# Softmax sums of a self attention: which operand of the matmul is the ones, and which engine adds

## The diff under test

The sums' matmuls now have a block of ones and zeros, 32 columns wide, as weights, and the added probabilities stream past it 128 columns at a time. The four query tiles write to four groups of 32 PSUM partitions, and the heads of a pair to either half of each group. The inverses are therefore a tile of 128x128 instead of 128x8, in two buffers, and are spread by matmuls whose weights are one column of the identity, repeated 64 times. VectorE's addition is removed; GpSimd adds chunk 0 to 1, then 2, then 3, for the first seven pairs. The last pair gets no additions: its four chunks stream past the ones and accumulate in PSUM bank 0, its spread inverses go to bank 1, and the order of the closing steps is another. `half_ones` holds ones in columns 16 to 31 of 48, and zeros elsewhere.

```diff
                                         QSTACK[rows, s, a.first(c):SEQ], start=True, stop=True)
                 last.then_inc(m_scoresT, 1)
 
+            def sum_rows(k, src, start, stop):
+                for e in range(2):
+                    for t in range(QT):
+                        last = T.matmul(PSUM[t * LANE:(t + 1) * LANE, k, 0:P], half_ones[:, 16 - 16 * e:48 - 16 * e],
+                                        src(e)[:, t * P:(t + 1) * P], start=start and e == 0, stop=stop and e == 1)
+                return last
+
             def sums(s):
 
-                pe.wait_ge(m_acc, b * PAIRS + s + 1)
-                pe.wait_ge(m_rows, a.stacks(b, min(s + 3, PAIRS)))
-                if s:
-                    pe.wait_ge(m_norm, b * PAIRS + s)
-                for t in range(QT):
-                    for e in range(2):
-                        at = e * SEQ + t * P
-                        last = T.matmul(PSUM[:, 7, 2 * t + e:2 * t + e + 1], acc01[s % 2][:, at:at + P], ones_col[:, :],
-                                        start=True, stop=True)
+                if s == PAIRS - 1:
+                    for c in range(QT):
+                        last = sum_rows(0, lambda e: a.probsT(s, c)[:, e, :], c == 0, c == QT - 1)
+                else:
+                    pe.wait_ge(m_acc, b * (PAIRS - 1) + s + 1)
+                    pe.wait_ge(m_rows, a.stacks(b, min(s + 3, PAIRS)))
+                    if s:
+                        pe.wait_ge(m_norm, b * PAIRS + s)
+                    last = sum_rows(7, lambda e: acc[s % 2][:, e * SEQ:(e + 1) * SEQ], True, True)
                 last.then_inc(m_sums, 1)
 
             def spread(s):
...
                 pe.wait_ge(m_rows, a.stacks(b, min(s + 4, PAIRS)))
                 for t in range(QT):
                     for e in range(2):
-                        last = T.matmul(PSUM[e * VD:(e + 1) * VD, 7, t * P:(t + 1) * P],
-                                        inv[:, 2 * t + e:2 * t + e + 1].to_broadcast([P, VD]), ident[:, :], start=True, stop=True)
+                        at = t * LANE + 16 * e
+                        last = T.matmul(PSUM[e * VD:(e + 1) * VD, 1 if s == PAIRS - 1 else 7, t * P:(t + 1) * P],
+                                        ident[:, at:at + 1].to_broadcast([P, VD]), inv_pair[s % 2], start=True, stop=True)
                 last.then_inc(m_spread, 1)
 
             def tile(n):
...
                 if s:
                     sums(s - 1)
             value(PAIRS - 1, 3)
+            pe.wait_ge(m_max, a.tiles(b, a.units * PAIRS))
+            sums(PAIRS - 1)
             spread(PAIRS - 2)
             finish(0, 6)
-            sums(PAIRS - 1)
-            finish(6, 1)
             spread(PAIRS - 1)
-            finish(7, 1)
+            finish(6, 2)
 
         def paired_scalar(act, b, a, values=None):
             A = nc.scalar
...
                     elif k >= 7:
                         act.wait_ge(m_values, a.groups(b, (k - 7) // 4 + 1))
                         if i < 3:
-                            act.wait_ge(m_acc, b * PAIRS + s - 1)
+                            act.wait_ge(m_acc, b * (PAIRS - 1) + s - 1)
                         else:
-                            act.wait_ge(m_acc01, b * PAIRS + s)
+                            act.wait_ge(m_acc01, b * (PAIRS - 1) + s)
                     probs, at = a.unit_probsT(s, i), a.scoresT_bank(k)
                     A.activation(probs, PSUM[:, at:at + 2, 0:probs.shape[2]], ACT.Exp).then_inc(m_exp, 1)
                     if i == 0 and s and not a.causal:
...
 
             def invert(s):
                 dve.wait_ge(m_sums, b * PAIRS + s + 1)
-                Vv.reciprocal(inv, PSUM[:, 7, 0:2 * QT]).then_inc(m_inv, 1)
+                k = 0 if s == PAIRS - 1 else 7
+                Vv.reciprocal(inv_pair[s % 2], PSUM[:, k, 0:P]).then_inc(m_inv, 1)
 
             def normalise(s):
                 dve.wait_ge(m_outs, a.groups(b, s + 1))
                 dve.wait_ge(m_spread, b * PAIRS + s + 1)
-                Vv.tensor_tensor(OT[:, s, :], OT[:, s, :], bank(7), ALU.mult).then_inc(m_norm, 1)
+                Vv.tensor_tensor(OT[:, s, :], OT[:, s, :], bank(1 if s == PAIRS - 1 else 7), ALU.mult).then_inc(m_norm, 1)
 
             def tile(n):
                 if n < a.units * PAIRS:
                     maxima(n)
                     if n % a.units == a.units - 1:
                         split_maxima(n // a.units)
-
-            def add23(s):
-                dve.wait_ge(m_exp, a.tiles(b, 4 * s + 4))
-                if s:
-                    dve.wait_ge(m_acc, b * PAIRS + s)
-                Vv.tensor_tensor(acc23.rearrange("p (e q) -> p e q", e=2), a.probsT(s, 2), a.probsT(s, 3), ALU.add)\
-                    .then_inc(m_acc23, 1)
 
             n = {"v": iter(range(8)), "t": iter(range(7))}
             for step in a.opening:
...
             for s in range(PAIRS):
                 ahead = 4 * s + 7
                 tile(ahead)
-                if s:
-                    add23(s - 1)
                 tile(ahead + 1)
                 tile(ahead + 2)
                 if s >= 2:
...
                 tile(ahead + 3)
                 if s:
                     invert(s - 1)
-            add23(PAIRS - 1)
+            invert(PAIRS - 1)
             normalise(PAIRS - 2)
-            invert(PAIRS - 1)
             normalise(PAIRS - 1)
 
         def paired_pool(pool, b, a):
             g = nc.gpsimd
 
-            for s in range(PAIRS):
+            for s in range(PAIRS - 1):
                 pool.wait_ge(m_exp, a.tiles(b, 4 * s + 2))
                 if s >= 2:
                     pool.wait_ge(m_sums, b * PAIRS + s - 1)
-                g.tensor_tensor(acc01[s % 2].rearrange("p (e q) -> p e q", e=2), a.probsT(s, 0), a.probsT(s, 1), ALU.add)\
-                    .then_inc(m_acc01, 1)
-                pool.drain()
-                pool.wait_ge(m_acc23, b * PAIRS + s + 1)
-                g.tensor_tensor(acc01[s % 2], acc01[s % 2], acc23, ALU.add).then_inc(m_acc, 1)
+                total = acc[s % 2].rearrange("p (e q) -> p e q", e=2)
+                g.tensor_tensor(total, a.probsT(s, 0), a.probsT(s, 1), ALU.add).then_inc(m_acc01, 1)
+                for c in (2, 3):
+                    pool.wait_ge(m_exp, a.tiles(b, 4 * s + c + 1))
+                    pool.drain()
+                    last = g.tensor_tensor(total, total, a.probsT(s, c), ALU.add)
+                last.then_inc(m_acc, 1)
             pool.drain()
 
 
...
-        acc01 = [QXA[:, 0:1024], PB[:, :, :].rearrange("p r n -> p (r n)")[:, 0:1024]]
+        acc = [QXA[:, 0:1024], QXA[:, 1024:2048]]
...
-        acc23 = QXA[:, 1024:2048]
         inv = rinv[:, :, :].rearrange("p a b -> p (a b)")
+        inv_pair = [PB[:, i, 0:P] for i in range(2)]
...
+            g.memset(half_ones[:, :], 0.0)
...
+            g.memset(half_ones[:, 16:32], 1.0)
```

More of the change, by code:

```diff
@@ L125, in decoder_kernel @@
         ones_col = sb("ones_col", [P, 1])
+        half_ones = sb("half_ones", [P, 48])
         tri_turn = sb("tri_turn", [P, 4 * PAIRS])
@@ L270, in decoder_kernel @@
         s_xi, s_xsp, s_xn = (sem("x1_" + n) for n in ("sums_inverted", "spread", "values_normalised"))
-        (m_parts, m_picked, m_stacked, m_scores, m_max, m_split, m_turned, m_rows, m_scoresT, m_exp, m_acc01, m_acc23,
+        (m_parts, m_picked, m_stacked, m_scores, m_max, m_split, m_turned, m_rows, m_scoresT, m_exp, m_acc01,
          m_acc, m_sums, m_inv, m_spread, m_norm, m_values, m_outs) = (sem("m_" + w) for w in (
             "parts", "picked", "stacked", "scores", "max", "max_split", "max_turned", "max_rows", "scores_T",
-            "exp", "sum01", "sum23", "sum0123", "sums", "inverted", "spread", "normalised", "values", "values_copied"))
+            "exp", "sum01", "sum0123", "sums", "inverted", "spread", "normalised", "values", "values_copied"))
         m_tri = sem("m_triangle_cleared")
```

## The program it belongs to

```python
cp = leaky_relu(einsum('btd,cd->btc', representations, Wc) + bc)
q = cp[..., :128].reshape(B, T, 16, 8)
k = cp[..., 128:256].reshape(B, T, 16, 8)
v = cp[..., 256:].reshape(B, T, 16, 64)
scores = einsum('bqhd,bkhd->bhqk', q, k) / SCALE
attn = softmax(scores, axis=-1)
out = einsum('bhqk,bkhd->bqhd', attn, v).reshape(B, T, 1024)
proj = leaky_relu(einsum('btv,dv->btd', out, Wo) + bo)
return representations + proj
```

## The kernel as it stood

| | |
|---|---|
| time, median of 3 | 2182.66 us |
| lowest and highest of the 3 | 2180.61 and 7277.3 us |
| profiled execution, its own time | 2181.97 us |
| its span in the trace | 2180.2 us |
| PE (TensorE matmuls) busy | 1857.0 us, 85% |
| DVE (VectorE) busy | 1041.6 us, 48% |
| ACT (ScalarE) busy | 888.6 us, 41% |
| POOL (GpSimd) busy | 466.5 us, 21% |
| share of the chain that ended last: PE, DVE, ACT, POOL | 64%, 8%, 6%, 5% |
| mean granted TensorE clock | 0.919 |

### Profiler output for the unedited kernel

How to read it: one execution, slowest core, us unless ns; L and a number is a source line. 1 busy time by engine, 2 the same in 40 slices (tenths; PEclk the granted TensorE clock), 3 DMA queues, 4 the chain that set the end, 5 groups by cost and what they waited for, 6 DMA issues and landing times.

```text
span 2180.2 us, 26879 instructions
## 1 busy us (share of the span) xinstructions
PE 1857.0 (85%) x10313; PEld 1082.0 (50%) x10313; DVE 1041.6 (48%) x2106; ACT 888.6 (41%) x1422; POOL 466.5 (21%) x555
## 2 busy tenths in 40 slices
PE   3598898977989888879898897898988978989788
PEld 2354544634455555544555565345544743555556
DVE  5575475544643353456333534463335255533442
ACT  2222222223535453345353633452635425535343
POOL 2475275300340021004200300042003001500020
PEclk8799999978999999989999998799999988999999
DMA  7000000000000000000000000000000000000000
GB/s 195 1 1 0 0 0 0 1 0 0 1 1 0 1 1 1 6 0 1 1 1 1 1 1 5 0 1 1 1 1 1 1 6 0 1 1 1 1 1 6
DMA packets 18259, 13.26 MB, mean 6 GB/s; under 512 B 7643, under 2 KB 14783, under 8 KB 18143
## 3 DMA queue, kind: packets, MB, share of 16 engines
q1 hardware_dynamic: 17951, 11.65, 1.9%
q10 hardware_dynamic: 192, 0.02, 0.0%
HBM read 10.55 MB, written 1.05 MB: 5 GB/s over the span
## 4 chain that ended last, share of the span: by engine, by line
PE 64%; issue 10%; DVE 8%; ACT 6%; POOL 5%; POOLq 5%; DVEq 1%; DMA 0%; SPq 0%; ACTq 0%
PE PSUM L1252 6%; PE PSUM L1418 5%; PE PSUM L1410 5%; PE PSUM L1296 5%; PE PSUM L421 4%; PE PSUM L1320 3%; PE PSUM L377 3%; PE PSUM L434 3%; POOLq L860 2%; PE PSUM L1383 2%; PE PSUM L1306 2%; POOLq L858 2%; POOL OTA L862 2%; POOL OTA L857 2%; PE PSUM L399 2%
## 5 line engine op out<-in xcount | busy, mean ns | idle before, releaser
L568 DVE TENSOR_REDUCE negmax<-PSUM 128x2 f32<-128x1024 f32 (+3 forms) x256 | 257.6, 1021 | 111.4 <-PE PSUM L383 63.4
L550 ACT ACTIVATE PTA<-PSUM 128x1024 f32<-128x1024 f32 (+1 forms) x224 | 214.0, 962 | 127.8 <-PE PSUM L421 120.5
L233 POOL TENSOR_TENSOR rstd<-var,neg_half 128x4 f32<-128x4 f32 (+1 forms) x33 | 33.5, 1015 | 973.8 <-DVE var L223 920.3
L2004 DVE TENSOR_REDUCE nmax<-PSUM 128x1 f32<-128x589 f32 x128 | 98.7, 771 | 176.9 <-PE PSUM L1297 176.9
L1252 PE MATMUL PSUM<-PTA,VA 128*64 128x512 f32 x512 | 145.7, 647 | 4.7 <-ACT OTA L529 2.2
L1665 ACT ACTIVATE PTA<-PSUM,V 128x512 f32<-128x512 f32 x128 | 87.8, 687 | 132.6 <-PE PSUM L1410 129.6
L1296 PE MATMUL PSUM<-KMA,QXA 128*128 128x512 f32 x256 | 136.5, 615 | 5.7 <-ACT VA L1624 3.1
L421 PE MATMUL PSUM<-QSTACK,KSTACK 64*128 64x512 f32 (+3 forms) x512 | 111.2, 454 | 21.8 <-ACT PTA L550 7.5
L1410 PE MATMUL PSUM<-YT,W 128*128 128x512 f32 x256 | 123.5, 631 | 0.0
L1418 PEld LDWEIGHTS PSUM<-W,PTA 128*128 128x128 f32 x1024 | 118.2, 192 | 9.9 <-issue 9.9
L1418 PE MATMUL PSUM<-W,PTA 128*128 128x128 f32 x1024 | 119.7, 275 | 0.0
(11 more groups left out here) (412 smaller groups left out, 3772.2 us busy)
## 6 DMA issues: line engine op xcount, KB each, us to landing
W<-in_L_ffn_W_dram SPq DMA_DIRECT2D x1, 2048.0 KB
out_dram<-X SPq DMA_DIRECT2D x4, 256.0 KB, 2.3
PTA<-in_L_attn_Wc_dram SPq DMA_DIRECT2D x1, 640.0 KB
PTA<-in_L_attn_Wo_dram SPq DMA_DIRECT2D x1, 512.0 KB
Wkv<-in_L_xattn_Wkv_dram SPq DMA_DIRECT2D x1, 512.0 KB
KMA<-in_L_attn_ttt_proj_dram SPq DMA_DIRECT2D x1, 256.0 KB
QXA<-in_L_ffn_w_up_dram SPq DMA_DIRECT2D x1, 256.0 KB
QXA<-in_L_ffn_w_down_dram SPq DMA_DIRECT2D x1, 256.0 KB
```

Of the source, the lines that this page charges most:

```text
L550: A.activation(probs, PSUM[:, at:at + 2, 0:probs.shape[2]], ACT.Exp).then_inc(m_exp, 1)
L568: last = Vv.tensor_reduce(negmax[:, s % 2, t, :], PSUM[:, k:k + 2, at:at + a.width(t)], AX.X, ALU.max, negate=True)
L2004: Vv.tensor_reduce(nmax[:, 0, i % 3:i % 3 + 1], PSF[:, at:at + XK], AX.X, ALU.max, negate=True).then_inc(s_max, 1)
```

## On the chip

Run time went down by 1.6%.

The kernel after takes 2149.61 us, median of 10 runs (2143.97 to 2155.56), against 2181.65 us for the kernel before in the same comparison. The ratio is 0.9843, with an interval of 0.9812 to 0.9874: faster, by 32 us at the medians, which is 1.5% and so within 2%. Times far above the others, such as 7277.3 us, were left out of the ratio.

The account below looks back on a forecast made before the run. The prediction took TensorE to set the pace of the self attention's pairs, with the sums in its line. Four rows saving 9.2 us in pairs and 0.9 in closing steps take 40 us from 2182.66: 2142 us, range 2133 to 2156.

Parts of the forecast that it names:

- What bounds the pairs: Self attention, 16 heads as 8 pairs per batch row: TensorE sets the pace, 10.22 us a pair, sums 1.88 us of it.
- GpSimd's three additions: Self attention pairs: three additions of 2.36 us, 7.1 us a pair, still fit a pair of about 8.9 us.
- The price of the new sums: Self attention pairs: sums fall from 1.88 to about 0.57 us, saving 1.31 us in each of 7 pairs, 9.2 a row.
- Why they are cheap: Sums in the pairs: ones become 32-column weights and 128 columns stream in four column tiles, about 0.57 us instead of 1.88.
- the half that decides: New sums in the pairs: four column tiles stream together, as in the causal attention, giving about 0.57 us a pair.
- Tiles that stream one after another: Alternative case for the new sums: 2.3 us a pair, 9.1 for the last, time near 2220 us, slower though within 2%.
- The other half: Old sums in the pairs: 1.88 us is dear because 16 records each load a 128x128 block to stream one column.
- The closing steps: End of each row: last pair's sums move ahead, pair 6's 1.1 us projection fills the last multiply's wait, saving about 0.9.
- The sum: Whole kernel: 4 x (9.2 + 0.9) = 40 us go from 2182.66, giving 2142 us.

## Afterwards

### Why the prediction was right, and where it missed

Predicted were 2142 us (2133 to 2156), most likely less than 2% below the kernel before; measured were 2149.61 us, 32 us less than before where 40 were forecast.

- **What bounds the pairs: right.** It was said that TensorE's own line of work sets the length of a pair of heads and that the sums stand in it. With the streamed sums alone put into the kernel before, all other engines' work left as it was but for longer reciprocals, the kernel took 2146.56 us (ratio 0.9832, interval 0.9813 to 0.9852) and a pair fell from 10.22 to 8.92 us. This is the main cause of the outcome: on the engine whose work fills a pair, 1.88 us of sums became 0.57. Taking additions from VectorE did nothing for a pair: with GpSimd's three additions alone put into the kernel before, the changed attention of the first row, where the clock by the end of the pairs was as before (granted 1.00), took 124.22 us, against 123.93. That whole kernel took 2209.21 us, at a mean granted clock of 0.907 where it was 0.919.
- **The price of the new sums: right.** 0.57 us had been read from the causal attention's four column tiles; the trace after shows 0.57.
- **Why they are cheap: right in the half that decides.** The old sums' price had been put down to loading 128x128 weights for one column, and the new price to four tiles that stream together. With the same 32-column weights, but all tiles in one column group (and nothing normalised), the sums took 1.87 us, those of the last pair 7.10, and the whole kernel 2202.77, slower than before. So it is the four groups at once that pay. The Trainium skill says the same on its page "TensorE: Matmul & The Clock Gate", "Part 3: Packing small matmuls — row/col tiling": matmuls that sit in different parts of the array run concurrently. The traces agree: 16 records in 0.57 us in four groups, in 1.87 us in one. Tiles that stream one after another had been priced at 2.3 us a pair, 9.1 for the last pair and 2220 us for the kernel, each above what was measured. The other half stays open: narrow weights in one group cost as much as the wide ones, so no run shows that the width of the loads made the old sums dear.
- **The closing steps: the term was mis-sized.** About 0.9 us a row were expected from running the sums of the last pair early, with the projection of pair 6, the last but one, in the wait for the last multiply. In the first row the time from pair 6's sums to the next transposes fell from 20.54 to 18.84 us; less the 1.31 us that those sums themselves saved, the new order brought 0.39. In the other three rows it fell to 18.59 or 18.60 us, so there it brought 0.64. The projection's 1.06 us did go into the wait, but the last pair's sums cost 1.88 us where they had cost 1.71, three handovers took 0.25 more, and in the first row alone the steps behind the projections 0.24 more. With the old order and streamed sums of added probabilities the same time is 18.58 us in all four rows: the direct sums of the last pair gain nothing.
- **GpSimd's three additions: they fit in time, as said, but the step missed what they do to VectorE.** They hold up its small operations in SBUF, in one profiled execution for long enough to stop TensorE for 2.37 us. They do not always: with the same additions beside the old sums, no copy or subtraction of 128x8 in the pairs took over 0.18 us.
- **The sum:** 36.4 us from the streamed sums of seven pairs in four rows (four times 6 x 1.30 + 1.31) and 2.3 from the closing order (0.39 and three times 0.64) would be 38.7. The changed attention of the four rows gave 37.2, because up to pair 6's sums the rows gained 7.85, 7.24, 7.55 and 6.96 us and not 7.80 each. The two spans differ by 38.2, of which 1.5 lie ahead of the first row's attention, where nothing was changed: that part is luck. The median differs by 32 because most executions of the kernel after are longer than the one profiled; one 12 us longer lost 3.4 us in the changed attention of one row, where TensorE waited those 2.37 us and then ran at the lower clock, and 8.2 us in stretches that the change doesn't touch, at a mean granted clock of 0.914 instead of 0.919. How often each of these strikes in the runs without a trace stays open.

### What to carry to other kernels

Where TensorE sums over partitions, make the ones the weights and stream the data, and put the pieces into different column groups: with fp32 data, 16 records of 128 columns took 0.57 us in four groups and 1.87 us in one, the price of the old form. Before moving an addition to GpSimd to relieve VectorE, ask whether VectorE is waited for at all, and which small VectorE operations between SBUF tensors will then run beside it. A gain read from one trace may stand in only part of the executions: look at the spread of times and granted clocks too.

### What the runs showed of the hardware that had not been expected

- **GpSimd's additions block VectorE's small operations in SBUF.** A copy and a subtraction of 128x8 take 0.17 us alone. Beside an addition of 2.36 us the copy ended with it, after 0.36 to 0.51 us in 20 of the 32 pairs of the kernel after; in one pair of another execution copy and subtraction took 1.54 and 2.22 us. Maxima that read PSUM kept their 1.22 us beside the same additions. The Trainium skill, "SBUF — State Buffer", "SBUF: two separate sides", says that GpSimd and a VectorE operation that has two inputs in SBUF, or is in a two-port mode, share a pair of ports, that whichever starts first has it for the whole of its instruction, and that the other "fully blocks". The traces agree, with ends 0.03 to 0.04 us apart.
- **The clock can fall although TensorE has no gap.** With the old sums and GpSimd's additions it went to 1.2 GHz right behind 1.88 us of loading 128-column weights for single streamed columns: TensorE was busy for all 6 us from 1480 to 1486 us, at a granted clock of 1.00, and for 3.99 of the 4 us from 1486 to 1490, at 0.57. In the first row the same instructions kept 2.4 GHz, and the kernel before kept it behind the same sums of the third row (1.00 from 1473 to 1495 us). What made the difference is open.
- **A reciprocal read from PSUM** takes 0.96 us for 128x128 and 0.21 us for 128x8. In the kernel after it lies off the path of the pairs.
